# A graph network kernel: one more tile of every turn is fetched without GpSimd

**Profile.** One profiled execution on the slowest core, in us unless ns is written; L12 is line 12 of the kernel. 1 busy time (PEld: TensorE's weight loads), 2 busy tenths in 40 slices (PEclk: granted clock), 3 DMA queues, 4 the chain that ended last, 5 costly groups with the idle time before them and its releaser, 6 DMA issues.

```text
span 3739.0 us, 72987 instructions
## 1 busy us (share of the span) xinstructions
PE 2288.2 (61%) x11195; PEld 1914.9 (51%) x11196; DVE 1840.3 (49%) x16430; ACT 1916.1 (51%) x11738; POOL 2768.2 (74%) x2940
## 2 busy tenths in 40 slices
PE   3565556566556555565565666665766766665666
PEld 2443444444444444344365656665666656665565
DVE  5454545454455545455444444444544444454454
ACT  4454545464555546455454545544644555464554
POOL 7777777777777777777477777777777777777775
PEclk8665666566666666666556656556655666666666
DMA  4222222222222222222122222322322222222322
GB/s 118 66 62 60 63 65 63 61 64 66 63 62 63 65 63 62 63 66 63 43 77 70 77 72 73 82 69 73 82 73 77 77 73 77 73 82 64 82 77 56
DMA packets 237463, 260.61 MB, mean 70 GB/s; under 512 B 134348, under 2 KB 145580, under 8 KB 236944
## 3 DMA queue, kind: packets, MB, share of 16 engines
q1 hardware_dynamic: 129400, 135.75, 12.4%
q0 software_dynamic: 93824, 96.26, 11.8%
q10 hardware_dynamic: 13784, 24.83, 2.1%
HBM read 243.66 MB, written 12.93 MB: 69 GB/s over the span
## 4 chain that ended last, share of the span: by engine, by line
POOL 65%; issue 24%; DVE 4%; PE 3%; DVEq 2%; ACT 1%; POOLq 1%; DMA 0%; ACTq 0%; SPq 0%
POOL gat L415 65%; DVE turned L302 2%; PE sum_ps L591 1%; DVEq L295 1%; PE z_ps L670 1%; DVEq L300 1%; PE z_ps L603 1%; POOLq L312 0%; PE wide_ps L644 0%; DVEq L334 0%; DVE x_b L823 0%; DVE gat L832 0%; PE z_ps L613 0%; DVE hot L773 0%; PE z_ps L623 0%
## 5 line engine op out<-in xcount | busy, mean ns | idle before, releaser
L415 POOL DMA_INDIRECT gat<-A_dram,idx x1480 | 1396.5, 944 | 491.8 <-issue 491.8
L415 POOL DMA_INDIRECT gat<-in_x,idx x1452 | 1370.8, 944 | 448.7 <-issue 442.3
L591 PE MATMUL sum_ps<-hot,msg 128*64 128x96 f32 (+1 forms) x6272 | 1014.3, 348 | 580.3 <-ACT msg L483 574.4
L302 DVE COPY turned<-nodes 64x1 f32 x14336 | 969.4, 149 | 716.4 <-issue 712.1
L591 PEld LDWEIGHTS sum_ps<-hot,msg 128*64 128x64 f32 (+1 forms) x6272 | 921.9, 214 | 677.5 <-ACT msg L483 667.4
L498 ACT ACTIVATE turned<-nodes 64x1 f32 x10752 | 1058.5, 186 | 342.1 <-issue 339.8
L670 PE MATMUL z_ps<-B_win,attr 97*128 97x64 f32 x3136 | 646.2, 394 | 435.5 <-ACT attr L540 435.4
L670 PEld LDWEIGHTS z_ps<-B_win,attr 97*128 97x128 f32 x3136 | 615.7, 302 | 472.9 <-ACT attr L540 259.3
L483 ACT ACTIVATE msg<-gat 128x512 f32<-128x512 f32 x392 | 246.2, 628 | 708.1 <-DVE gat L835 518.2
L773 DVE TENSOR_TENSOR hot<-dst_rel,wide_ps 128x768 f32<-128x768 f32 x392 | 367.5, 943 | 301.3 <-issue 301.3
L832 DVE TENSOR_TENSOR gat<-z_ps,gat 128x512 f32<-128x512 f32 x392 | 256.2, 653 | 488.9 <-PE z_ps L623 161.7
(11 more groups left out here) (83 smaller groups left out, 775.0 us busy)
## 6 DMA issues: line engine op xcount, KB each, us to landing
attr<-in_dst_row SPq DMA_DIRECT2D x196, 384.0 KB
attr<-in_ea SPq DMA_DIRECT2D x196, 256.0 KB
gat<-A_dram,idx POOLq DMA_INDIRECT x1480
gat<-in_x,idx POOLq DMA_INDIRECT x1452
idx<-in_src SPq DMA_DIRECT2D x395, 4.0 KB
B_win<-B_dram SPq DMA_DIRECT2D x196, 24.0 KB
x_b<-in_x ACTq DMA_DIRECT2D x15, 224.0 KB, 2.8
x_b<-x_dram ACTq DMA_DIRECT2D x15, 224.0 KB, 2.9
```

Source lines behind the costliest of these rows:

```text
L302: ins = copy(turned[:, SLOTS[u], e:e + 1], col)
L415: pool.indirect_dma_start(out=gat[:, u, j * D:(j + 1) * D], out_offset=None, in_=table[:, :], in_offset=bass.IndirectOffsetOnAxis(ap=idx[: ...
L591: mm = pe.matmul(sum_ps[u % 2][0:rows, 0:WIN], msg[:, u, j, 0:rows], hot[:, u, j, :], start=(j == 0), stop=(j == TILES - 1))
```

**Timings so far.**

| | before |
|---|---|
| time, median of 3 runs | 3741.92 us (3740.09 to 3742.0) |
| profiled execution's own time | 3740.85 us |
| its span in the trace | 3739.0 us |
| GpSimd busy | 2768.2 us (74%), 2932 gathers |
| VectorE busy | 1840.3 us (49%) |
| ScalarE busy | 1916.1 us (51%) |
| TensorE matmul busy | 2288.2 us (61%), mean granted clock 0.622 |
| DMA | 237463 packets, 260.61 MB |
| chain that ended last | GpSimd 65%, issue 24%, VectorE 4%, TensorE 3% |

**Reference program.**

```python
def layer0(x, src, dst, edge_attr, W, b, eps):
    msg = relu(x[src] + edge_attr)
    agg = segment_sum(msg, dst, num_segments=12500)
    return relu(((1.0 + eps) * x + agg) @ W.T + b)

def layer1(h, e, src, dst, W1, b1, W2, b2):
    m = relu(concatenate([h[src], h[dst], e], axis=1) @ W1 + b1) @ W2 + b2
    return segment_sum(m, dst, num_segments=12500)

x = layernorm(x + layer0(x, src, dst, edge_attr_64, W, b, eps))
x = layernorm(x + layer1(x, edge_weight1, src, dst, W1, b1, W2, b2))
```

**Change tried.** One more group of every turn loses its last gather in both layers: five groups in layer 0, four in layer 1. In group 6 of either layer, the upper 64 rows of that tile now come from SyncE, which loads 64 node numbers into registers and issues one DMA of one row for each, spread over the steps by `ROW_PARTS`; a last DMA moves these rows into `gat`. The lower 64 come as columns by ScalarE. The other picked groups are dealt out anew between VectorE (two groups, as before) and ScalarE (64 columns a turn more than before).

```diff
-VEC_PICKED = ({3: (0, 0, 0, 1, 1, 1, 2, 2), 5: (2, 3, 3, 3, 3, 4, 4, 4)},
-              {3: (0, 0, 0, 1, 1, 1, 2, 2), 5: (2, 3, 3, 3, 3, 4, 4, 4)})
-ACT_PICKED = ({4: (0, 0, 0, 1, 1, 1, 2, 2), 6: (2, 3, 3, 3, 4, 4, 4, 5)},
-              {6: (0, 0, 1, 1, 2, 2, 3, 3)})
+VEC_PICKED = ({2: (0, 0, 0, 0, 1, 1, 1, 1), 4: (2, 2, 2, 2, 3, 3, 3, 3)},
+              {2: (0, 0, 0, 0, 1, 1, 1, 1), 4: (2, 2, 2, 2, 3, 3, 3, 3)})
+ACT_PICKED = ({3: (0, 0, 0, 1, 1, 1, 2, 2), 5: (2, 3, 3, 3, 3, 4, 4, 4), 6: (4, 5, 5, 5)},
+              {5: (0, 0, 1, 1, 2, 2, 3, 3), 6: (3, 4, 4, 5)})
+ROWS_OF = ((6, TILES - 1), (6, TILES - 1))
+ROWS = P // 2
+ROW_PARTS = ((8, 8, 8, 8, 8, 12, 12), (12, 12, 12, 16, 12, 0, 0))
+ROWS_ON, ROWS_THERE = (6, 4), (6, 5)
...
+            def fetch_rows(table, layer, t, step):
+                first, count = sum(ROW_PARTS[layer][:step]), ROW_PARTS[layer][step]
+                if not count:
+                    return
+                nodes = [sp.alloc_register(f"row{next(row_no)}") for _ in range(count)]
+                sp.load(nodes, row_src[layer][:, bass.ds(t * ROWS + first, count)])
+                for e, node in enumerate(nodes):
+                    row = sp.snap(node, donate=True, min_val=0, max_val=N - 1)
+                    p = P - ROWS + first + e
+                    sp.dma_start(rows_b[p:p + 1, :], table[bass.ds(row, 1), :]).then_inc(row_fetched, 16)
+
+            def rows_to_group(layer, m, step):
+                g, j = ROWS_OF[layer]
+                if step == ROWS_ON[layer]:
+                    all_rows = sp.snap(m * (16 * ROWS))
+                    sp.wait_ge(msg_made[g], m)
+                    carry_wait(sp)
+                    sp.wait_ge(row_fetched, all_rows)
+                    carry_wait(sp)
+                    sp.dma_start(gat[P - ROWS:P, g, j * D:(j + 1) * D], rows_b[P - ROWS:P]).then_inc(rows_on, 16)
+                if step == ROWS_THERE[layer]:
+                    all_on = sp.snap(m * 16)
+                    sp.wait_ge(rows_on, all_on)
+                    carry_wait(sp)
+                    sp.sem_inc(rows_there, 1)
+
             def load_groups0(k):
...
                         sp.dma_start(attr[:, u, :], ea_v(t, u)).then_inc(attr_in[u], 16)
-
-
+                        fetch_rows(x, 0, t, u)
+                        rows_to_group(0, m, u)
...
                         sp.dma_start(hotT[WIN:WIN + 1, u % 2].rearrange("p j q -> p (j q)"), ew_v(t, u)
                                      ).then_inc(ew_in[u], 16)
+                        fetch_rows(A_dram, 1, t, u)
+                        rows_to_group(1, m, u)
...
-                if u in PICKED[layer]:
+                if u == ROWS_OF[layer][0]:
+                    dve.tensor_copy(gat[0:P - ROWS, u, gathered_cols:], z_ps[u % 2][0:P - ROWS, gathered_cols:])
+                    ins = dve.tensor_tensor(gat[P - ROWS:P, u, gathered_cols:], z_ps[u % 2][P - ROWS:P, gathered_cols:],
+                                            gat[P - ROWS:P, u, gathered_cols:], ALU.add)
+                elif u in PICKED[layer]:
                     ins = dve.tensor_copy(gat[:, u, gathered_cols:], z_ps[u % 2][:, gathered_cols:])
...
+                    if u == ROWS_OF[0][0]:
+                        dve.wait_ge(rows_there, m)
                     add_up(0, u, m)
```

More of the change, by code:

```diff
@@ L1 @@
+import itertools
 from contextlib import ExitStack
@@ L33 @@
 LN_EPS = 1e-5
-ZERO_COLS = 395
+ZERO_COLS = 316
 STEPS = 5
@@ L38 @@
 IDX_BEHIND = 4
-VEC_PICKED = ({3: (0, 0, 0, 1, 1, 1, 2, 2), 5: (2, 3, 3, 3, 3, 4, 4, 4)},
-              {3: (0, 0, 0, 1, 1, 1, 2, 2), 5: (2, 3, 3, 3, 3, 4, 4, 4)})
-ACT_PICKED = ({4: (0, 0, 0, 1, 1, 1, 2, 2), 6: (2, 3, 3, 3, 4, 4, 4, 5)},
-              {6: (0, 0, 1, 1, 2, 2, 3, 3)})
+VEC_PICKED = ({2: (0, 0, 0, 0, 1, 1, 1, 1), 4: (2, 2, 2, 2, 3, 3, 3, 3)},
[4 more added lines that the diff above has]
+ROWS = P // 2
+ROW_TURNS = TURNS
+ROW_PARTS = ((8, 8, 8, 8, 8, 12, 12), (12, 12, 12, 16, 12, 0, 0))
+ROWS_ON, ROWS_THERE = (6, 4), (6, 5)
 PICKED = tuple({**vec, **act} for vec, act in zip(VEC_PICKED, ACT_PICKED))
@@ L47 @@
 PICKS = len(SLOTS)
-assert all(v < u and len(steps) * CHUNK == P for picks in PICKED for u, steps in picks.items() for v in steps)
+assert all(v < u and len(steps) * CHUNK in (ROWS, P) for picks in PICKED for u, steps in picks.items() for v in steps)
+assert all(sum(parts) == ROWS for parts in ROW_PARTS)
 assert set(PICKED[1]) <= set(PICKED[0]) and WIN + PICKS <= P and PICKS <= BLK and COLS >= TURNS * P
@@ L129, in build @@
         turned = sb("turned", [D, PICKS, P])
+        row_src = [nodes1[p:p + 1, 0:ROW_TURNS * ROWS].bitcast(I32) for p in (WIN + PICKS, WIN + PICKS + 1)]
+        rows_b = sb("rows_b", [P, D])
         idx = sb("idx", [P, RING, TILES], I32)
@@ L201, in build @@
         sum_kept = ring_sem("sum_kept")
+        row_src_in = sem("row_src_in")
+        row_fetched = sem("row_fetched")
+        rows_on = sem("rows_on")
+        rows_there = sem("rows_there")
         attr_in = ring_sem("attr_in")
         attr_up = ring_sem("attr_up")
-        picked_up = ring_sem("picked_up")
+        picked_up = {u: sem(f"picked_up{u}") for u in SLOTS}
         ew_in = ring_sem("ew_in")
@@ L212, in build @@
         B_spread = ring_sem("B_spread")
-        picked = ring_sem("picked")
+        picked = {u: sem(f"picked{u}") for u in SLOTS}
         res_in = sem("res_in")
@@ L306, in build @@
         ALL_STORED = 16 * (1 + 3 * BATCHES)
+        row_no = itertools.count()
         start_regs = {nc.sync.engine: nc.sync.alloc_register("window_start")}
@@ L349, in _ @@
         def _(sp):
+            for (g, j), nodes in zip(ROWS_OF, row_src):
+                sp.dma_start(nodes.rearrange("o (t e) -> o t e", t=ROW_TURNS),
+                             src_row.rearrange("o (t u j p) -> o t u j p", u=RING, j=TILES, p=P)[:, :, g, j, P - ROWS:]
+                             ).then_inc(row_src_in, 16)
+            def fetch_rows(table, layer, t, step):
[22 more added lines that the diff above has]
+                    sp.sem_inc(rows_there, 1)
             def load_groups0(k):
@@ L357, in load_groups0 @@
                         sp.dma_start(attr[:, u, :], ea_v(t, u)).then_inc(attr_in[u], 16)
+                        fetch_rows(x, 0, t, u)
+                        rows_to_group(0, m, u)
+            sp.wait_ge(row_src_in, 32)
             load_groups0(0)
@@ L724, in _ @@
             dve.memset(one_eps[:], 1.0)
+            dve.memset(turned[:, SLOTS[ROWS_OF[0][0]], P - ROWS:P], 0.0)
             dve.memset(x1T[D:D + 1], 1.0)
@@ L892, in turn1 @@
                     dve.wait_ge(B_spread[u], own + 1)
+                    if u == ROWS_OF[1][0]:
+                        dve.wait_ge(rows_there, m)
                     add_up(1, u, m)
```

**Effect.** The kernel now needs 15.3% more time.

The changed kernel takes 4315.55 us (median of four runs, 4304.55 to 4322.27) against 3741.96 us: 1.1529 times as long, 95% interval 1.1516 to 1.1543. It is slower by 573.6 us. The profiled execution has a span of 4320.4 us against 3739.0.

A forecast was written before the change was run, and what follows sets the result against it. The prediction took GpSimd's gathers to bound the kernel before, and the lengthened chain of sums behind them after. It put 290 us for layer 0 and 150 us for layer 1 on top of 3742: 4180 us, range 4060 to 4290.

The forecast's parts named there:

- GpSimd bounds before, and one gather fewer a turn is worth 70 us: GpSimd's gathers set the pace before, 1.25 us each; one fewer in each of 56 turns saves 70 us.
- VectorE's copies moved forward: VectorE's 16 chunks, now four on each of steps 0 to 3, make group 4's sum about 8 us later in layer 0.
- ScalarE's tail: Layer 0, ScalarE's copies behind groups 4 and 5: group 6's sum comes 17.8 us after group 4's, against 12.9 us.
- The term for layer 0, 290 us: A turn of layer 0 grows by about 12.5 us, 10.5 of it beyond the slack: some 290 us.
- 2 us of slack: Layer 0's sums on VectorE waited for gathers only 60.2 us, about 2 us a turn; growth beyond that is the new bound.
- The term for layer 1, 150 us: Front-loading and ScalarE's extra 64 columns add 9 to 10 us a turn, some 5.5 beyond the slack: 150 us.
- SyncE should just fit, with a risk in layer 1: SyncE's 64 row loads a turn should just fit, with a risk in layer 1; no size given.

**Why the prediction had the direction and the cause, but too small a loss.**

**The main cause.** The change adds copies to a chain that had hardly any slack. In each group a sum on VectorE, the ReLU on ScalarE, column copies on both, the lift on TensorE and the next sum follow one another. Before, GpSimd's gathers and this chain ran at nearly the same pace: a turn of layer 0 lasted 65.5 us, and its 52 gathers at 1.25 us make 65. The change speeds up the gathers and slows the chain: 51 gathers would make 64 us, and the turn lasts 78.3. Measured one on the other: the new deal of the groups (which engine copies for which group, and behind which step) with nothing added takes 3921.96 us, 180 us over the kernel before; SyncE's rows and one gather fewer a turn make it 3985.46 us; ScalarE's 64 columns for group 6 bring 4315.55 us, the largest part, 330 us. With the same copies and rows in another order, VectorE's as before the change and ScalarE's last step in layer 0 short again, the kernel took 4059.36 us. So at least 256 of the 573.6 us come from where the copies stand. The other 317 us remain with the added work in that order, and what a third order would take off them was not tried.

**GpSimd bounds before, and one gather fewer a turn is worth 70 us: right as a condition, and lost.** The sums wait for a gather once in the changed kernel, and GpSimd waits 296.9 us for messages and 310.0 us for indices. The Trainium skill, "Perfetto Trace Analysis", section "Identifying the Most-Contended Engine", tells to optimize the engine with the highest occupancy first. Before the change that was GpSimd with 74%, and the trace agrees: it has 65% of the chain that ended last. In the changed kernel GpSimd is still the busiest, with 63%, and that chain has none of it, so there the measurement decides against going by occupancy. What limits the changed kernel is the chain behind GpSimd, of which no engine is busier than 56%.

**VectorE's copies moved forward, ScalarE's tail: right.** The prediction had VectorE's copies on the first four steps, and ScalarE's behind the sums of groups 4 and 5, lengthen the chain. The forecast for layer 0 was about 12.5 us more a turn and 17.8 us from the sum of group 4 to that of group 6. The medians of the six steps add up to 56.25 us against 43.36, 12.9 more, and the last two to 17.1 us. Without ScalarE's half tile the last step of layer 0 falls from 8.57 to 1.96 us, while the first five stay within 0.4 us.

**The term for layer 0, 290 us: mis-sized, the layer lost 358.5.** The prediction let 12.5 us more a turn be shortened by 2 us of slack, and put the stretch from group 6 to the next turn at nothing. Its own parts, 8 us from VectorE's copies and 4.9 from ScalarE's tail, add up to 12.9 us, as measured, and not to 12.5; over 28 turns that is 11 us. The slack is the larger miss. It was the 60.2 us for which sums waited for gathers, taken as free, but much of that waiting cost nothing. VectorE's timeline of the kernel before, the sums of groups 5 and 6 in a turn that ends with a batch:

```profile
1106.98 0.62 DVE L832 TENSOR_TENSOR gat<-z_ps,gat 128x448 f32<-128x448 f32 x1 [0.88 <-PE z_ps L623]
...
1113.56 0.62 DVE L832 TENSOR_TENSOR gat<-z_ps,gat 128x448 f32<-128x448 f32 x1 [4.80 <-DMA gat<-in_x,idx]
```

The last sum waited 4.80 us for a gather, but its step took 6.6 us where the median of this step is 5.12: in the turn before, without a wait for a gather, the lift had held the same sum up by 3.27 us. Over the layer the steps before averaged 44.6 us a turn (1249.8 over 28) against 43.36 for the sum of medians, so the slack was about 1.3 us at most. The steps lost 334.4 us, 11.9 a turn, so only 1.0 of the 12.9 us was absorbed. The turns' ends add another 24 us, of which 17 go when ScalarE's half tile is left out.

**The term for layer 1, 150 us: mis-sized, the layer lost 224; the turn's end was left out.** The steps lost 157.3 us, close to the forecast, but by luck. Forecast were 9 to 10 us more a turn with 4 of them absorbed; the medians grew by 7.1 us (45.87 to 52.97), and about 1.5 was absorbed. The other 64.9 us lie between the last sum of a turn and the first of the next. There ScalarE idles before it begins the turn, put down to issue; the lines L537 and L591 are those of its first instruction in a turn. From the lists of waits, the kernel before, the changed kernel, and the changed kernel without ScalarE's half tile:

```profile
ACT L537 <- issue: 77.7, 27, 4.4
```

```profile
ACT L591 <- issue: 146.1, 27, 7.4
```

```profile
ACT L591 <- issue: 58.8, 13, 4.6
```

The gap stays without SyncE's rows (149.3 us). Without ScalarE's added columns it is 4.5 us after a batch, near the 4.2 of before, and no longer 7, and the turns' ends take 533.2 us instead of 591.1. So it goes with the columns in ScalarE's loop; why they lengthen it stays open.

**SyncE should just fit, with a risk in layer 1: right for the changed kernel, where taking all its rows away brings 14 us.** It is close behind, though: without ScalarE's half tile, ScalarE waits 320.0 us in layer 1 for destinations that SyncE issues behind its rows, and in the other order of the same work 246.4 us.

The time lies 26 us above the range's upper end of 4290. The two terms were too small by 68 us in layer 0 and by 74 us in layer 1, both from the profiled execution, which took 4322.27 us; together they make up the whole distance from 4180. Of these 142 us, 89 are the turns' ends, which the prediction put at nothing, and most of the rest is slack in layer 0 that wasn't there.

**What to carry to other kernels.**

Before work is taken off the engine that bounds, count the slack of the chain behind it: from step to step in the timeline, not from the total of waits, because a wait that ends with the bounding engine may have covered another that is nearly as long. Work that is moved to an engine with half its span idle is free only if it lies in that idle time. Here ScalarE takes its program in order, so behind one step's ReLU it can't copy any earlier for the next step, and the same copies in another order were worth 256 us. Look at a turn's end too, and not only at its steps. The last steps of a turn look like the worst place: ScalarE's half tile there cost layer 0 215 us, while in the first steps, together with SyncE's rows and with VectorE's copies as before, it cost 146. The two were measured on different orders of the other copies, so this is a hint and no proof.

**What was not expected of the hardware.**

ScalarE's gap at the start of a turn of layer 1 grew from 1.6 to 3.9 us, and after a batch from 4.2 to 7 us, with 64 more copies in its loop. The page's queue of instruction loads, before and after:

```profile
q14 instruction: 451, 3.69, 0.3%
```

```profile
q14 instruction: 728, 5.96, 0.4%
```

It moved 451 packets in the kernel before, 587 with ScalarE's columns but no rows, 591 with rows but not these columns, 728 with both. The Trainium skill, "Runtime: NRT & Kernel Launch", section "Instruction fetch mechanics", says that a taken branch whose target isn't in the engine's small window of instructions must first fetch it by DMA. The growth of the queue and of the gap agrees with that; that the gap is this fetch was not tried and stays open.

A row load with its address from a register costs SyncE 0.40 us to issue (twelve in 4.81 us). By an estimate from this figure, 64 of them take about 26 us of every turn; a turn of layer 1 in the changed kernel lasts 74.6 us (2089.3 over 28).
